# Splitting the second gated chunk's gate and up weights before the last two transposed batches

### What is the reference?

```python
def lora_add(base, inp, A, B):
    Ab = A[layer_idx][lora_indices]
    Bb = B[layer_idx][lora_indices]
    t = jnp.einsum('bri,bni->bnr', Ab, inp)
    return base + jnp.einsum('bor,bnr->bno', Bb, t) * SCALE
gate = lora_add(jnp.einsum('bnh,fh->bnf', x, W_gate), x, A_gate, B_gate)
up = lora_add(jnp.einsum('bnh,fh->bnf', x, W_up), x, A_up, B_up)
act = jax.nn.silu(gate) * up
down = lora_add(jnp.einsum('bnf,hf->bnh', act, W_down), act, A_down, B_down)
```

### What was edited?

`split_gu(1)` moves, on ScalarE and on VectorE, from chunk 0 to the place between the first half's two LoRA results and the turning of batches 6 and 7. `ahead_of(0)` now gives nothing, so that chunk 0 no longer splits for chunk 1; all later chunks are as they were. The order of TensorE's list does not change.

```diff
     def ahead_of(k):
 
-        m = k + 1 if k < CHUNKS else k if k > CHUNKS else None
+        m = k + 1 if 0 < k < CHUNKS else k if k > CHUNKS else None
         return m if m is not None and m < 2 * FC else None
...
             to_x(b)
         lora_t(0)
         lora_t(1)
+        split_gu(1)
         to_x(NB - 2)
         to_x(NB - 1)
         lora_t(2)
...
         to_x(5)
         lora_t(0)
         lora_t(1)
+        split_gu(1)
         to_x(6)
         to_x(7)
         lora_t(2)
```

### What does the profiler show before the change?

The page is one execution under the profiler, slowest core; times in us unless marked ns, Lnnn a source line. Parts: engine busy times, 40 slices in busy tenths (PEclk is TensorE's granted clock), DMA queues, the critical chain, the costliest instruction groups (busy, mean ns, idle before and its releaser), DMA issues. The chain is left out here.

```text
span 1798.4 us, 26398 instructions
## 1 busy us (share of the span) xinstructions
PE 1730.3 (96%) x9529; PEld 1483.8 (83%) x9529; DVE 1235.1 (69%) x2478; ACT 890.5 (50%) x2211; POOL 845.5 (47%) x830
## 2 busy tenths in 40 slices
PE   3999999999999999999999999699899998999999
PEld 3888888888888888888888888488778886887786
DVE  8788888888888888888888887475563434333332
ACT  5566666666666666666666565253431102332231
POOL 5777777776777777777777774130110002000000
PEclk9999999999999999999999999899999999999999
DMA  7333333333333333333332222352351100220120
GB/s 261 113 106 101 96 101 110 95 100 96 107 101 96 102 109 94 101 99 104 101 96 93 89 80 74 122 189 93 118 204 47 48 36 18 71 88 35 53 76 24
DMA packets 58642, 172.86 MB, mean 96 GB/s; under 512 B 14176, under 2 KB 14816, under 8 KB 54544
## 3 DMA queue, kind: packets, MB, share of 16 engines
q1 hardware_dynamic: 40752, 126.15, 20.3%
q0 software_dynamic: 17760, 45.02, 8.6%
HBM read 164.80 MB, written 6.31 MB: 95 GB/s over the span
## 5 line engine op out<-in xcount | busy, mean ns | idle before, releaser
L464 ACT ACTIVATE att_pt<-att_ps 128x512 fp32r<-128x512 f32 x320 | 191.8, 600 | 301.4 <-PE att_ps L346 301.3
L330 PE MATMUL att_ps<-att_w,att_x_pk 128*128 128x512 f32 (+1 forms) x1536 | 303.8, 348 | 26.3 <-DVE att_w L566 17.6
L566 DVE TENSOR_TENSOR att_pt<-att_ps,att_pt 128x512 fp32r<-128x512 f32 x320 | 220.8, 690 | 133.1 <-ACT att_pt L464 132.8
L295 POOL DMA_INDIRECT att_v_raw<-in_v_cache,att_idx_all x256 | 267.1, 1044 | 77.9 <-issue 77.9
L339 PE MATMUL att_ps<-att_kt,att_qt 128*128 128x320 f32 x1536 | 287.6, 322 | 3.5 <-DVE att_qt L566 3.0
L295 POOL DMA_INDIRECT att_k_raw<-in_k_cache,att_idx_all x256 | 250.6, 979 | 71.8 <-issue 68.8
L330 PEld LDWEIGHTS att_ps<-att_w,att_x_pk 128*128 128x128 f32 x1536 | 238.9, 192 | 54.7 <-issue 20.2
L352 PE MATMUL att_ps<-att_pt,att_v 128*128 128x512 f32 x960 | 279.7, 399 | 2.4 <-DVE att_pt L566 2.4
L339 PEld LDWEIGHTS att_ps<-att_kt,att_qt 128*128 128x128 f32 x1536 | 227.1, 189 | 3.9 <-DVE att_qt L566 3.2
L506 ACT ACTIVATE att_prob<-att_prob,att_low 128x640 f32<-128x640 f32 x256 | 210.9, 824 | 21.3 <-DVE att_low L660 21.3
L660 DVE CUSTOM_DVE_ANT_0 att_prob<-att_ps,att_mask 128x640 f32<-128x640 f32 x256 | 208.3, 814 | 0.7 <-PE att_ps L339 0.7
(11 more groups left out here) (294 smaller groups left out, 2497.7 us busy)
## 6 DMA issues: line engine op xcount, KB each, us to landing
att_x_pk<-x_scr SPq DMA_DIRECT2D x62, 512.0 KB, 3.8
att_mask<-mask_scr SPq DMA_DIRECT2D x64, 320.0 KB, 3.6
att_w_raw<-in_w_all SPq DMA_DIRECT2D x56, 320.0 KB, 2.9
raw<-in_w SPq DMA_DIRECT2D x20, 768.0 KB, 4.3
mid_m_raw<-in_mask SPq DMA_DIRECT2D x8, 1024.0 KB, 5.1
raw<-in_w_exp SPq DMA_DIRECT2D x8, 1024.0 KB, 4.9
att_k_raw<-in_k_cache,att_idx_all POOLq DMA_INDIRECT x256, 2.6
att_v_raw<-in_v_cache,att_idx_all POOLq DMA_INDIRECT x256, 2.8
```

The lines of the kernel that those rows point to most:

```text
L295: pool.indirect_dma_start(out=raw[:, t % 2, k, :], out_offset=None, in_=rows, in_offset=bass.IndirectOffsetOnAxis(ap=idx_all[:, t, k:k + 1 ...
L330: mm = pe.matmul(ps[:, out:out + n], x_pk[:, t % 2, a, k, :], weights(t, b, col + k * n, n), start=(i == 0 and k == 0), stop=(i == 2 and k ...
L464: act.activation(out, src, ACT.Copy).then_inc(done, 1)
L566: dve.tensor_tensor(out, src, high.bitcast(F32), ALU.subtract).then_inc(done, 1)
```

### How fast was the old version?

| what | value |
|---|---|
| time, median of 3 runs | 1798.0 us |
| the profiled execution: its time, its span | 1800.21 us, 1798.4 us |
| TensorE (PE) busy | 1730.3 us, 96% |
| VectorE (DVE) busy | 1235.1 us, 69% |
| ScalarE (ACT) busy | 890.5 us, 50% |
| mean granted TensorE clock | 0.987 of full |
| longest wait of TensorE from 1290 us on: line 1457 for the low part of `w_b` | 6.9 us |

### What did the forecast say?

TensorE was taken to bound the stretch, with one 6.92 us hole. A gain of about 3 us if the clock falls, 5.1 us if it holds, was taken as 3.4 us: 1794.6 us, between 1792.0 and 1797.8.

### Did it help?

Run time stayed within half a per cent, down by 0.18%.

The changed kernel takes 1795.24 us (median of 12 runs, 1792.64 to 1796.58) where the kernel before, measured beside it, takes 1798.22 us (12 runs, 1795.94 to 1801.93). The ratio is 0.9982, with a 95% interval of 0.9975 to 0.9990: 3.2 us of 1798, between 1.8 and 4.5 us. It is a small gain, clear of the noise.

What follows compares the result with a forecast made beforehand.

Steps and rivals of the forecast that it cites:

- The wait moves from the weights to the SiLU, 2.84 us earlier.: TensorE before chunk 1's gate: product waits for chunk 0's SiLU, starts some 2.84 us earlier, hole shrinks to about 4.1 us.
- The moved work fits where it goes.: Ahead of the second half's LoRA product: last turned batches estimated done at 1514.2 us, wanted at about 1516.
- The clock is the loose term: 1.7 to 2.3 us lost again if it falls.: At chunk 1's gate product: a clock fall again costs 1.7 to 2.3 us, leaving a gain of about 3 us.
- a clock that holds: At chunk 1's gate product: if the clock does not fall, the gain is 5.1 us.
- Later chunks move up whole.: Chunks behind the gap: they stay bound by TensorE and move up whole; no separate size given.
- The strongest way to be slower: Moved split late, holds up LoRA product, opens second hole, clock fall in each: about 1799.5 us; chance of slower 0.05.

### Why the prediction held, and which term was off

The main cause of the measured outcome: before the change, TensorE stood idle for 6.92 us between the second half's LoRA product and chunk 1's gate product, because the weights for that gate were split only after chunk 0's SiLU, first by copies on ScalarE and then by subtractions on VectorE. With the split made earlier TensorE waits only for that SiLU, and the gap is 4.17 us. That is 2.75 us, and 0.51 us more come from the clock, whose fall now costs that product less. The kernel went from 1798.22 to 1795.24 us, a ratio of 0.9982 (0.9975 to 0.9990); the prediction was 1794.6 us, with a chance of 0.83 for a change within 0.3%.

- *The wait moves from the weights to the SiLU, 2.84 us earlier.* It did, by 2.75 us: TensorE starts 0.14 us behind the SiLU's end, where it started 0.06 us behind the subtractions. Moving only ScalarE's copies shortened the gap to 4.64 us, so their place behind the SiLU was most of the old wait. Taking the SiLU's table load out of the way shortened the gap from 4.17 to 2.74 us, so the SiLU is the bound that is left.
- *The moved work fits where it goes.* It does: the last turned batches are done 1.41 us before the LoRA product starts, and from the first LoRA product's start to the second's end TensorE takes 18.85 us (1501.02 to 1519.87), and took 18.86 (1502.94 to 1521.80). The estimate of VectorE's time was off, though. It took the subtractions at 1.23 + 0.42 = 1.65 us, as in their old place; the large one took 1.92 us in the new one, and the two 2.25 us together. The slack covered the 0.6 us.
- *The clock is the loose term: 1.7 to 2.3 us lost again if it falls.* It fell, and the loss was overestimated. The forecast set the gate product against 2.80 us, half of a LoRA product's 5.60; at a clock of 1.00 the same product took 3.00 us, with the table load moved and with the gap filled. So the loss was 5.07 - 3.00 = 2.07 us before, where the forecast had 2.27, and is 4.56 - 3.00 = 1.56 us now, below the forecast's low end. Both losses came out too large, and in the difference that largely falls away: 2.27 less 1.7 to 2.3 us still holds the measured 0.51. That the clock would fall was left open by the forecast: its 3.4 us lie between the "about 3 us" of this case and the 5.1 us of a clock that holds, and the trace shows 3.28. Here chance has a part: the clock fell 4.15 us behind the LoRA product, just as TensorE started, where before it had fallen 4.54 us behind it, and no run shows what sets the place of the fall. With the gap filled by 18 unused products the gate product ran in 3.00 us at a clock of 1.00, with the weights' transfer at 406 GB/s beside it, so the clock and not the transfer is the price.
- *Later chunks move up whole.* They do: behind the gate product the rest of the kernel has the same length to 0.02 us (3.28 against 3.26).
- *The strongest way to be slower*, a moved split that holds up the LoRA product and opens a second gap, did not come.

The table load ahead of the SiLU takes 1.28 us in the traces. The Trainium skill, in "ScalarE: Activation LUTs", section "What ACT_TABLE_LOAD costs", gives about 1283 ns for it, and the trace agrees; it adds about 1380 ns of drain to each switch, and here the load starts 0.03 us behind the copy before it and the SiLU 0.01 us behind the load, so that no drain of that length can be seen. With the load moved to idle time the gap shrank by 1.43 us, 0.15 more than the load itself, as the SiLU then started 0.09 us ahead of the copy's end; 1.43 us is what the switch cost the gap. The measurement decides.

### What carries over to other kernels?

Before work is moved off a wait, look for what would end last once it is gone: here that was 2.84 us away and not 6.92, and that bounded what the gap could give. A gap on TensorE is paid twice, once by its length and once by the clock that falls behind it, so shortening it below the point where the clock falls is worth more than the microseconds taken off; the cheapest next step here was one SiLU of one column, issued where ScalarE has nothing to do, which in its trace gave 1.43 us of the gap and 1.56 us of the clock. Where a gain is a few microseconds, measure from an event just ahead of the change, since the unchanged part of the kernel alone moved by 1.93 us between two profiled executions, and by 5.55 us between the changed kernel and the one with the copies alone moved.

### What did the runs show of the hardware?

The granted clock went from 1.00 to 0.50 even when TensorE had already started again or was just starting. It fell some 4.5 us after the last product in the kernel before, inside the gap; about 4.15 us in the changed one, as the next product began; and about 5.0 us with the copies alone moved, 0.4 us after the new start. With a gap of 2.74 us it did not fall. But the gap alone does not decide: in the kernel before, 0.87 us of idle time near 1678 us, behind small products (32 rows), were followed by a fall at 1680, and the other four traces show a fall at that place too. After the gap ahead of chunk 1's gate the clock came back after some 6.8 us in the kernel before, and after some 3.4 us in the changed one. The two levels are those (1.2 and 2.4 GHz) that the Trainium skill names in "TensorE: Matmul & The Clock Gate", section "What's actually happening", and the windows of a whole microsecond at either level agree (0.50 and 1.00).

VectorE's subtraction of 128 x 1024 took 1.92 us in its new place in three kernels, against 1.23 us in the old. GpSimd's additions on `xs` ran from 1507.25 to 1510.25 beside it. The smaller subtraction just ahead of it took 0.94 us there, and 0.69 us where GpSimd was idle; it did so before the change too (0.93). The second of GpSimd's two additions took 1.75 us, where the others take 1.3. A subtraction that reads one side from PSUM was no longer beside GpSimd: 0.68 us at 1500.27 in the kernel before, within an addition from 1500.08 to 1501.38. That the two engines hold each other up is argued from these rows; no run took the additions away.
